# The attention's skip on the value path: the staging of normalised columns moves from ScalarE to GpSimd

**Profiler page.** The page is one execution under the profiler, slowest core; times in us unless marked ns, Lnnn a source line. Parts: engine busy times, 40 slices in busy tenths (PEclk is TensorE's granted clock), DMA queues, the critical chain, the costliest instruction groups (busy, mean ns, idle before and its releaser), DMA issues. The chain is left out here.

```text
span 2279.6 us, 53126 instructions
## 1 busy us (share of the span) xinstructions
PE 1870.3 (82%) x16246; PEld 1397.2 (61%) x16246; DVE 1607.1 (70%) x4215; ACT 1487.1 (65%) x3680; POOL 539.6 (24%) x801
## 2 busy tenths in 40 slices
PE   3999817879987999999969988714888985889898
PEld 2666517778875999999746666511366632346643
DVE  5777677889976888888544678874686487457346
ACT  2777503288879888888755577733765653666676
POOL 1555314000000000000331223241265421136321
PEclk9999959889999999999979999956999998899999
DMA  4000010030000000000000012132221143222067
GB/s 168 1 0 0 0 57 0 1 148 0 0 1 0 2 0 0 0 0 0 1 1 2 2 30 30 29 47 73 99 78 70 57 145 99 106 79 89 22 202 240
DMA packets 56114, 107.14 MB, mean 47 GB/s; under 512 B 9936, under 2 KB 13008, under 8 KB 54352
## 3 DMA queue, kind: packets, MB, share of 16 engines
q1 hardware_dynamic: 46800, 96.34, 11.8%
q0 software_dynamic: 4608, 8.39, 2.6%
q10 hardware_dynamic: 4608, 1.16, 0.3%
HBM read 55.53 MB, written 50.33 MB: 46 GB/s over the span
## 5 line engine op out<-in xcount | busy, mean ns | idle before, releaser
L1348 PE MATMUL bank<-l_pt,X 128*128 128x128 f32 x2176 | 265.6, 275 | 0.0
L1282 DVE SCALAR_TENSOR_TENSOR X<-X 128x256 f32<-128x256 f32 x544 | 227.2, 479 | 46.1 <-ACT X L1311 45.8
L1348 PEld LDWEIGHTS bank<-l_pt,X 128*128 128x128 f32 x2176 | 254.2, 192 | 0.0
L1311 ACT ACTIVATE X<-X 128x256 f32 (+1 forms) x544 | 232.1, 501 | 3.3 <-PEq L1163 3.3
L1390 POOL TENSOR_TENSOR Y<-Y,X 128x512 f32 x32 | 40.0, 1268 | 764.7 <-ACT X L1425 764.7
L1089 PE MATMUL bank<-X,l_q 128*128 128x128 f32 x1280 | 156.5, 278 | 9.6 <-DVE l_q L1043 9.6
L1089 PEld LDWEIGHTS bank<-X,l_q 128*128 128x128 f32 x1280 | 150.3, 194 | 10.8 <-DVE l_q L1043 9.9
L2254 PE MATMUL bank<-l_ws_parts,l_pj_high 64*128 64x256 f32 x1024 | 126.6, 307 | 30.4 <-POOL l_pj_low L2239 13.3
L1337 PE MATMUL bank<-c_eye,X 128*128 128x128 f32 x1088 | 143.1, 275 | 5.6 <-DVE X L1282 5.6
L1043 DVE SCALAR_TENSOR_TENSOR l_q<-X,l_q 128x256 f32<-128x256 f32 x320 | 132.2, 479 | 4.4 <-ACT l_q L1118 3.9
L1118 ACT ACTIVATE l_q<-X 128x256 f32<-128x256 f32 x320 | 133.6, 493 | 0.0
(11 more groups left out here) (332 smaller groups left out, 4836.1 us busy)
## 6 DMA issues: line engine op xcount, KB each, us to landing
chunks_kept<-l_nz_x SPq DMA_DIRECT2D x64, 256.0 KB, 2.0
gates_kept<-l_pj_g SPq DMA_DIRECT2D x64, 256.0 KB, 2.0
l_ot_x<-chunks_kept SPq DMA_DIRECT2D x64, 256.0 KB, 3.3
l_ot_g<-gates_kept SPq DMA_DIRECT2D x64, 256.0 KB, 3.9
X<-in_x SPq DMA_DIRECT2D x4, 2048.0 KB, 14.4
x_kept<-Y SPq DMA_DIRECT2D x8, 1024.0 KB, 10.6
l_pt<-x_kept POOLq DMA_DIRECT2D x32, 256.0 KB, 4.3
out_x<-l_ot_o SPq DMA_DIRECT2D x32, 256.0 KB, 2.1
```

The lines of the kernel that those rows point to most:

```text
L1282: last = dve.scalar_tensor_tensor(out=values[:, g % 2, n, :], in0=t.xs_flat[:, ds(2 * p + 1, 1), :].rearrange("p a n -> p (a n)"), scalar= ...
L1311: ins = act.activation(values[:, g % 2, n, :], t.xs_flat[:, ds(2 * p, 1), :].rearrange("p a n -> p (a n)"), ACT.Identity, scale=t.v[:, ds( ...
L1348: mm = pe.matmul(m.ps[4 + 2 * par + b][:, 0:N], v_sb[:, g % 2, b, n * P:(n + 1) * P], t.pt[:, b, 4 * g + n, :], start=(g == 0 and n == 0), ...
```

**Starting point.**

| | before |
|---|---|
| median of 3 runs | 2283.93 us (2283.51 to 2285.76) |
| the profiled execution's own time | 2281.47 us |
| its span in the profile | 2279.6 us |
| PE busy, whole span | 82% |
| DVE busy | 70% |
| ACT busy | 65% |
| POOL busy | 24% |
| 700 to 716 us: ACT / PE / DVE / POOL busy | 16.00 / 13.30 / 10.40 / 0.00 us |

**Reference program.**

```python
xn = _inorm(xa, norm1_w, norm1_b)
...
v = _fno_layer(xn, Vcw, Vsw, H, W)       # spectral convolution + skip
...
av = jnp.einsum('bnts,bnsk->bntk', p_attn, vf)
...
p = _fno_layer(av, Pcw, Psw, H, W)       # spectral convolution + skip
a = _inorm(p + xa, attn_w, attn_b)
```

**Patch.** GpSimd writes the staged columns, by a multiplication with the scale and an addition of the bias, for all 32 chunks in a loop that is written out. ScalarE's loop holds the takes alone.

```diff
-            def stage_chunk(c, par):
-                act.activation(stage[:, par], y_cols[:, ds(c * ROWS, ROWS), :], ACT.Identity,
-                               scale=m.gn[:, 0:1], bias=m.gn[:, 1:2]).then_inc(s.sk_stage, 1)
-
             def take(c, par):
...
-            for par in range(2):
-                stage_chunk(par, par)
-            with act.Fori(0, NCH // 2 - 1) as c2:
+            with act.Fori(0, NCH // 2) as c2:
                 for par in range(2):
                     take(2 * c2 + par, par)
-                    stage_chunk(2 * c2 + par + 2, par)
-            for par in range(2):
-                take(NCH - 2 + par, par)
+
+        @block.gpsimd
+        def _(pool):
+            for c in range(NCH):
+                if c >= 2:
+                    pool.wait_ge(s.sk_turned, c - 1)
+                pool.tensor_scalar(stage[:, c % 2], y_cols[:, c * ROWS:(c + 1) * ROWS, :], m.gn[:, 0:1], m.gn[:, 1:2],
+                                   ALU.mult, ALU.add).then_inc(s.sk_stage, 1)
```

**Forecast.** The prediction took ScalarE to pace the stage, and afterwards a two-chunk cycle at 1.45 us a chunk. 18.6 us from the pace and about 1.3 from the start, together about 20 us less, gave 2264 us, range 2258 to 2274.

**After the run.** The edit saved 0.62% of the run time.

The changed kernel takes 2269.41 us, median of 4 runs (2267.37 to 2270.03), against 2283.72 us before (4 runs, 2281.13 to 2285.76). The ratio is 0.9938, 95% interval 0.9925 to 0.9952: 14.3 us less. The profiled execution took 2269.28 us with a span of 2267.5 us.

What follows compares the result with a forecast made beforehand.

Steps and rivals of the forecast that it cites:

- ScalarE was the pace: In this stage ScalarE, never idle, issues one staging copy and two takes per chunk, 31 intervals of 2.05 us; others wait.
- GpSimd can carry it: Staging on idle GpSimd: its nearest strided copy takes 1.06 us, at worst 1.56 beside VectorE; scale and bias add little.
- the feared slowing of both: GpSimd and VectorE both walk Y strided; if they slow each other, 1.55 to 1.7 us a chunk, gain 11 to 16.
- the way to a slower kernel: GpSimd's staging under contention takes 2.3 us a chunk and becomes the pace: about 2292 us; slower by over 0.2%, chance 0.03.
- the start: At the stage's start, takes no longer stand behind two staging copies on ScalarE: about 1.3 us more gain.
- the round take, products, transposes: New limit over two chunks of one parity: 1.09, 0.85, 0.66 and about 0.3 handing over; 2.9 us, 1.45 a chunk.
- further off: TensorE's weight loads in the stage were held further from limiting than the 1.45 us cycle and VectorE; no size given.
- the 18.6 us forecast for the pace: Over the stage's 31 intervals, each shrinks from 2.05 to about 1.45 us, saving 18.6 us.
- the 1.29 us forecast for VectorE: VectorE's updates, two back to back in 2.58 us, 1.29 each, put it just below the 1.45 us cycle as limit.

**Why the prediction was right in direction and 5 us too large.**

**Right: ScalarE was the pace, and it was on the path.** Before the change it never idled and put out a staging copy and two takes every 2.08 us in the even part. The main cause of the 14.3 us is that the staging left it: 2.03 us a chunk became 1.60, 13.4 us over 31 chunks. The kernel with half of the change shows the same: with only every second chunk's staging on GpSimd, ScalarE was still nearly full (0.15 us idle in two chunks), the chunk took 1.62 us, and the kernel 2272.1 us. So ScalarE's load sets the pace only down to about 1.61 us, where another limit begins.

**Right: GpSimd can carry it.** From a strided copy of 1.06 us (1.56 at worst) the forecast was an operation little above. It took 1.24 us, and GpSimd waited 0.37 us in each chunk. VectorE's update, also strided over Y, went from 1364 to 1375 ns on average, so the feared slowing of both, and with it the way to a slower kernel, did not come about. The prediction gave that slowing 1.55 to 1.7 us a chunk and a gain of 11 to 16 us; the measured 1.61 and 14.3 us lie in these bands by coincidence, as their cause is another. The Trainium skill, "SBUF — State Buffer", section "SBUF: two separate sides", says that VectorE and GpSimd lock each other out when VectorE runs in a two-port mode, or has two inputs in SBUF while GpSimd reads SBUF. The update's second tensor comes from a PSUM bank, so the second condition isn't met; which mode the update runs in no row shows. The 11 ns agree with there being no lock.

**Right in size, by luck: the start.** The forecast put it at 1.3 us, because takes no longer stand behind two staging copies; the first update comes 1.4 us earlier within the stage. But the first take did not stand behind the copies alone: before, it started at 671.10 us, when both the two copies (671.05) and the first chunk's transposes (671.06) had just ended. The gain comes from elsewhere. GpSimd starts to stage 0.03 us into the stage where ScalarE, which first copied the norm, started 1.03 us in, so the first transposes start 1.07 us earlier, and the first products took 1.58 us instead of 1.98 us.

**Wrong in size: what limits afterwards.** The forecast took the round take, products, transposes for the limit at 1.45 us a chunk and called TensorE's weight loads "further off". The chunk took 1.61 us; 31 times 0.16 is 5.0 us, which is nearly all of what is missing between the 18.6 us forecast for the pace and the 13.4 us measured. The time, 2269.4 us, still lies in the stated range of 2258 to 2274. That round doesn't bind: with the take made 0.23 us shorter (one activation instead of two, with batch 0's norm for both halves) the chunk stayed at 1.61 us. TensorE's stream binds: with one of the four transposes left out, the chunk fell by that load's whole 0.11 us, to 1.50.

**What was mis-sized is TensorE's stream.** Its loads alone are 0.85 + 0.42 = 1.27 us a chunk, just under the 1.29 us forecast for VectorE, which fits the forecast's "further off"; the forecast has no term for gaps in this stream. Between the two groups stands a gap of 0.17 us, twice a chunk, which makes 1.61. In most of the stage the trace before showed gaps of 0.49 and 0.32 us there, put down to ScalarE, so this part lay hidden in waits. It stood bare for one chunk near the stage's start, 676.16 to 677.77 us, with gaps of 0.17 us and a cadence of 1.61 us. The gap is not the loop's register work (written out, it stayed at 0.17 us) and not what a wait costs (a further wait added nothing). It goes with the change between products on half of the array's columns and transposes on all of it: with the eight narrow products of a chunk replaced by four on the whole width (batch 1's own matrix left out), both gaps vanished and the chunk fell to 1.41 us. There TensorE waits in turn for VectorE's update of the chunk before in the same bank: products 1.16 us, update 1.38 us and 0.28 us between them make 2.82 us for two chunks. That is read from the trace and not tested. VectorE itself, forecast at 1.29 us, started updates as little as 1.32 us apart. And where two groups of narrow products follow each other, only 0.07 us lie between their loads. The Trainium skill, "TensorEngine Tiling (Array Packing)", section "Tiling Modes", says that changing the tiling mode drains the TensorE. These runs agree: each change goes with a gap of 0.17 us.

**What to carry to other kernels.**

When an engine that sets the pace is relieved, the next limit is not the sum of the busy times of the others: gaps that were hidden in its waits come out. Look for a stretch of the trace before in which the next engine had work in hand; here one chunk at the stage's start showed the later pace. Add up the next engine's stream with its own gaps, the changes between narrow and full-width matmuls among them, before naming the new pace. And moving part of a load is enough once the next limit is reached; here half of it brought the chunk to 1.62 us of a possible 1.61.

**What the runs showed of the hardware.**

- A change between matmuls of 64 output partitions and transposes of 128 costs TensorE's weight loads 0.17 us each way; at the stage's start, where the transposes' four loads took 0.72 us instead of 0.42 at a granted clock of 0.50, the gap was 0.33 us (674.08 us in the kernel before). A group on one width has no such gap ahead of the next on the same width: none between full-width products and transposes, 0.07 us between two groups of narrow products.
- The 16 narrow loads of a chunk take 0.85 us. With half as many on the full width the group takes 0.97 us, and the next overlaps it. So two narrow products beside each other cost about one full one, and the two changes add 0.34 us to a chunk.
- A met semaphore wait among 16 weight loads added nothing to their 0.85 us.
- GpSimd's scale and bias on 512 elements, read with a stride, took 1.24 us against ScalarE's 1.37 for the same work, and VectorE's update beside it went from 1364 to 1375 ns.
